# Scores and values of an image transformer taken four heads at a time, with all eight PSUM banks dealt by one table

### What is the reference?

```python
h = patches(images) @ W.T + b                      # 64 images, 196 tokens, 192 channels
n = layernorm(h)
q, k, v = qkv(n)                                   # 12 heads of 16
attn = q * hd**-0.5 @ k.T
bias = take_along_axis(q * hd**-0.5 @ rpe_w, buckets, axis=3)
h = h + (softmax(attn + bias) @ v) @ proj_w.T + proj_b
n = layernorm(h)
scores = sigmoid(n @ router_w.T)                   # top 2 of scores + balance_bias
hid = square(relu(n @ w1[e]))                      # every expert e, and w_fc_sh
h = h + shared + sum_e combine[e] * (hid @ w2[e])
```

### Which lines change?

Scores and values are issued for four heads at once, one in each group of 32 rows or columns: scores at every fourth half step and values two half steps later, where before a unit's scores and the values of another unit stood in every second half step. Heads 0, 2, 4, 6, then 1, 3, 5, 7, then 8, 10, 9, 11 form a four, in both images alike. All eight banks are dealt by a table that models when each use begins and ends and takes the bank that is free the longest. Three kinds of task move: two transposes by a half step (with the first value product), and the split of the first expert weights from half steps 1 to 7 to half steps 9, 11, ... 21; one load of the second pair's patches goes ahead of the attention weights. The attention output of an image is copied out in two copies of 128 rows where it was three of 64, and two clearings of `o` go. Waits for the scores, the second product and the output become waits on the banks' own counts.

```diff
-HEADS_OF = ({0: ((0, 2), (1, 3), (4, 6), (5, 7), (8, 10), (9, 11)),
-             1: ((4, 6), (5, 7), (0, 2), (1, 3), (8, 10), (9, 11))})
+FOUR_HEADS = ((0, 2, 4, 6), (1, 3, 5, 7), (8, 10, 9, 11))
...
-SCORE_BANKS, RING_BANKS = 3, 3
+BANKS = 8
...
-LN1_LATER, XN1_LATER, XT_LATER = 12, 13, 14
-QK_LATER, V_LATER = (17, 19, 21, 23, 25), (15, 24)
+LN1_LATER, XN1_LATER, XT_LATER = 12, 13, 15
+QK_LATER, V_LATER = (17, 19, 21, 23, 25), (16, 24)
...
-INV_AT, INV_T_AT, PROJ_AT, LN2_AT, XN2_AT, X2T_AT = -1, 1, (3, 3), 4, 5, 6
+INV_AT, INV_T_AT, PROJ_AT, LN2_AT, XN2_AT, X2T_AT = -1, 1, (3, 3), 4, 5, 7
...
-FC_LOW_AT = tuple(1 + i for i in range(7))
+FC_LOW_AT = tuple(9 + 2 * i for i in range(7))
...
+def bank_table():
+    until = [float(FIRST - BANKS + n) for n in range(BANKS)]
+    uses, fulls, table = [0] * BANKS, [0] * BANKS, {}
+    def take(key, start, end):
+        b = min(range(BANKS), key=lambda n: until[n])
+        until[b] = max(end, until[b], start)
+        uses[b] += 1
+        fulls[b] += key[0] not in ("out", "y")
+        table[key] = b, uses[b], fulls[b]
+    for h in range(FIRST, LAST):
+        if h % 4 == 2 and 0 <= h // 4 + 1 < FOURS:
+            for e in range(4):
+                take(("sc", h + 2 + e), h, h + e + 0.5)
+        if h % 4 == 0 and 0 <= h // 4 - 1 < FOURS:
+            Q = h // 4 - 1
+            if Q % 3 != 1:
+                take(out_key(Q), h, h + (4.6 if Q % 3 == 0 else 0.6))
+        if 0 <= h < ALL_HEADS:
+            take(("pt", h), h, h + 0.4)
+        for i, task in enumerate(planned(h)):
+            at = h + 0.3 + 0.1 * i
+            if task[0] in ("tok", "qk", "v", "proj", "fc", "logt", "gt"):
+                take(task, at, at + 0.5)
...
+            elif task[0] == "y" and task[3] == 0:
+                last = next(n for n in range(h, LAST) if (*task[:3], HT - 1) in planned(n))
+                take(task[:3], at, last + 1.0)
+    return table
...
+            load_x(1, 0)
             load(attn_loads, attn_w_in)
             load(mask_loads, masks_in)
-            for t in range(TILES):
+            for t in range(1, TILES):
                 load_x(1, t)
...
-                if N // 2 >= PROBT_BUFS // 2:
-                    act.wait_ge(pv_done, N // 2 - 1)
+                if N >= PROBT_BUFS:
+                    act.wait_ge(pv_done, N // 4)
...
+            def scores(Q):
+                pair, img, _ = place(4 * Q)
+                if img == 0:
+                    emptied(pe, "qk", pair, (1, 2, 4)[Q % 3])
+                for e in range(4):
+                    wait_free(pe, "sc", 4 * Q + e)
...
                 for half in range(2):
...
-                    for e in range(2):
...
+                    for e in range(4):
+                        n = place(4 * Q + e)[2]
+                        slot = slice(row_group(n) * SLOT, (row_group(n) + 1) * SLOT)
+                        last = nc.tensor.matmul(psum("sc", 4 * Q + e)[0:HALF, half * TOKENS:(half + 1) * TOKENS],
+                                                queries[slot, buf, Q % 3, rows], k[slot, buf, Q % 3 // 2, keys],
                                                 start=True, stop=True)
...
+            def values(Q):
...
+                for e in range(4):
+                    emptied(pe, "pt", 4 * Q + e)
                 for jt in range(2):
-                    for e in range(2):
...
+                    for e in range(4):
+                        n = place(4 * Q + e)[2]
+                        slot = slice(row_group(n) * SLOT, (row_group(n) + 1) * SLOT)
+                        last = nc.tensor.matmul(psum(*out_key(Q))[slot, 0:TOKENS], v[:, 2 * img + jt, n * SLOT:(n + 1) * SLOT],
+                                                probs_t[:, e, jt, :],
+                                                start=Q % 3 != 1 and jt == 0, stop=Q % 3 != 0 and jt == 1)
...
-                if not odd and 0 <= S + 1 < ALL_UNITS:
-                    scores(S + 1)
-                if not odd and 0 <= S - 1 < ALL_UNITS:
-                    values(S - 1)
-                if 0 <= S < ALL_UNITS:
-                    probs_transposed(2 * S + odd)
+                if at % 4 == 2 and 0 <= at // 4 + 1 < FOURS:
+                    scores(at // 4 + 1)
+                if at % 4 == 0 and 0 <= at // 4 - 1 < FOURS:
+                    values(at // 4 - 1)
+                if 0 <= at < ALL_HEADS:
+                    probs_transposed(at)
```

More of the change, by code:

```diff
@@ L34 @@
 LAST_ROWS = HID - 128 * (HT - 1)
[L35 to L38, removed]
+PAIR_HEADS = 2 * HEADS
+ALL_HEADS = PAIRS * PAIR_HEADS
+FOURS = ALL_HEADS // 4
 WARMERS = 3
@@ L274, in vit_kernel @@
         weights_split, qk_high_ready, fc_high_ready, fc_low_ready = sem("weights_split"), sem("qk_high_ready"), sem("fc_high_ready"), sem("fc_low_ready")
-        ring_full = [sem(f"ring_full_{i}") for i in range(RING_BANKS)]
-        ring_free = [sem(f"ring_free_{i}") for i in range(RING_BANKS)]
+        bank_full = [sem(f"bank_full_{i}") for i in range(BANKS)]
+        bank_free = [sem(f"bank_free_{i}") for i in range(BANKS)]
         h_pb_ready = sem("h_pb_ready")
@@ L318, in vit_kernel, with psum, wait_free @@
                       (b_rt[:], a["b_rt"]), (w_out[:], a["w_out"])]
[L320 to L330, removed]
+        TABLE = bank_table()
+        def psum(*key):
+            return bank[TABLE[key][0]]
+        def wait_free(engine, *key):
+            b, n, _ = TABLE[key]
+            if n > 1:
+                engine.wait_ge(bank_free[b], n - 1)
         def filled(engine, *key):
-            n = RING_NO[key]
-            engine.wait_ge(ring_full[n % RING_BANKS], n // RING_BANKS + 1)
+            b, _, n = TABLE[key]
+            engine.wait_ge(bank_full[b], n)
         def emptied(engine, *key):
-            n = RING_NO[key]
-            engine.wait_ge(ring_free[n % RING_BANKS], n // RING_BANKS + 1)
+            b, n, _ = TABLE[key]
+            engine.wait_ge(bank_free[b], n)
         def full(ins, *key):
-            ins.then_inc(ring_full[RING_NO[key] % RING_BANKS], 1)
+            ins.then_inc(bank_full[TABLE[key][0]], 1)
         def free(ins, *key):
-            ins.then_inc(ring_free[RING_NO[key] % RING_BANKS], 1)
+            ins.then_inc(bank_free[TABLE[key][0]], 1)
         NORMS = [((1, task[1]) if task[0] == "ln2" else (0, task[1]))
@@ L357, in vit_kernel, with hid_unused @@
         GATED_NO = {key: n for n, key in enumerate(key for key in HID_NO if key[1] < RT)}
-        def y_bank(f, b):
-            return SCORE[0] if b and f == PAIRS - 1 else Y
+        def hid_unused(engine, f, j):
+            n = y_order(f, 1).index(j)
+            if n == HT - 1:
+                engine.wait_ge(y_done[1], f + 1)
+            else:
+                engine.wait_ge(y_used, (HT - 1) * f + n + 1)
         block = ctx.enter_context(nc.Block())
@@ L415, in _ @@
             for b in range(2):
[L416 removed]
+                emptied(sp, "y", PAIRS - 1, b)
                 sp.dma_start(out[PAIRS - 1, 2 * b:2 * b + 2].rearrange("i q c -> q i c"),
@@ L444, in bias_of @@
             def bias_of(U):
-                pair, img, u = unit(U)
+                pair, img, _ = place(2 * U)
                 buf = U % TILE_BUFS
-                if u == 0:
+                if 2 * U % HEADS == 0:
                     emptied(pool, "v", pair, img)
@@ L480, in _ @@
             pool.wait_ge(constants_set, 1)
-            pool.memset(plain(w_fc[CHI:128, 1, 1, :]), 0.0)
-            pool.memset(o[64:128, :, 1, 0:TOKENS], 0.0).then_inc(constants_set, 1)
+            pool.memset(plain(w_fc[CHI:128, 1, 1, :]), 0.0).then_inc(constants_set, 1)
             pool.wait_ge(constants_set, 2)
-            pool.memset(o[0:64, :, 1, TOKENS:PT], 0.0).then_inc(constants_set, 1)
-            pool.wait_ge(constants_set, 3)
             for at in range(FIRST, LAST):
-                S, odd = divmod(at, 2)
-                if not odd and 0 <= S + 2 < ALL_UNITS:
-                    bias_of(S + 2)
+                if at % 2 == 0 and 0 <= at // 2 + 2 < ALL_HEADS // 2:
+                    bias_of(at // 2 + 2)
                 for task in planned(at):
@@ L545, in exponentials @@
             def exponentials(N):
-                U, e = divmod(N, 2)
-                pair, img, u = unit(U)
-                n = head_of(U, e)
+                pair, img, n = place(N)
                 for half in range(2):
-                    act.wait_ge(max_ready, 2 * N + half + 1)
+                    if half == 0:
+                        act.wait_ge(max_ready, N + 1)
+                    else:
+                        emptied(act, "sc", N)
                     last = nc.scalar.activation(
@@ L560, in probst_out, with o_out @@
                 filled(act, "pt", N)
-                if N // 2 >= PROBT_BUFS // 2:
-                    act.wait_ge(pv_done, N // 2 - 1)
[L563 to L571, removed]
+                if N >= PROBT_BUFS:
+                    act.wait_ge(pv_done, N // 4)
```

(96 more changed lines are left out.)

133 lines of the change are left out of this document (62 added, 71 removed).

### What did one profiled run look like?

How to read it: one execution, slowest core, us unless ns; L and a number is a source line. 1 busy time by engine, 2 the same in 40 slices (tenths; PEclk the granted TensorE clock), 3 DMA queues, 4 the chain that set the end, 5 groups by cost and what they waited for, 6 DMA issues and landing times.

```text
span 418.0 us, 7657 instructions; the slowest of 8 cores (404.3 to 418.0 us)
## 1 busy us (share of the span) xinstructions
PE 366.3 (88%) x2474; PEld 300.5 (72%) x2474; DVE 211.9 (51%) x923; ACT 203.0 (49%) x657; POOL 213.7 (51%) x473
## 2 busy tenths in 40 slices
PE   6787969789897978999999789999997799796896
PEld 3676846558685757788777677887775678685896
DVE  1252445644675595445586845556682553530222
ACT  1103675547854656567555656664754564020221
POOL 5004899996866486546366874544768300000000
PEclk9968786879998898999999899999999799998899
DMA  6991111001100007200000061000003710003511
GB/s 180 300 307 52 32 30 29 7 24 30 32 0 2 0 3 182 51 2 0 2 2 2 14 204 46 0 2 1 2 2 41 189 35 2 0 2 41 183 39 29
DMA packets 13784, 21.94 MB, mean 52 GB/s; under 512 B 2408, under 2 KB 11056, under 8 KB 13488
## 3 DMA queue, kind: packets, MB, share of 16 engines
q1 hardware_dynamic: 13744, 21.45, 18.8%
HBM read 20.19 MB, written 1.25 MB: 51 GB/s over the span
## 4 chain that ended last, share of the span: by engine, by line
PE 61%; DVE 10%; POOL 9%; issue 8%; ACT 6%; SPq 2%; DMA 2%; POOLq 0%
PE bank L883 17%; PE bank L1047 15%; PE bank L948 7%; PE bank L961 6%; PE bank L978 6%; PE bank L893 5%; ACT probs L552 3%; PE bank L1002 2%; SPq L369 2%; POOL bias_tile L463 2%; POOL own_tile L457 2%; DVE xn L699 2%; DMA x<-in_x 2%; POOL bias_tile L468 1%; POOL rstd L428 1%
## 5 line engine op out<-in xcount | busy, mean ns | idle before, releaser
L552 ACT ACTIVATE probs<-probs,low 98x196 f32<-98x196 f32 x192 | 86.6, 454 | 49.6 <-DVE low L738 49.6
L457 POOL TENSOR_SCALAR own_tile<-ident,diff 98x98 f32<-98x98 f32 x192 | 64.5, 354 | 79.3 <-DVE low L738 63.0
L1047 PE MATMUL bank<-w_out,hid 128*98 128x192 f32 x448 | 94.1, 350 | 10.9 <-ACT hid L601 9.3
L1047 PEld LDWEIGHTS bank<-w_out,hid 128*98 128x98 f32 x448 | 73.5, 176 | 17.1 <-ACT hid L601 12.9
L728 DVE SCALAR_TENSOR_TENSOR bank<-wide_masks,diff,bank 98x140 f32<-98x140 f32 x192 | 60.7, 361 | 41.6 <-PE bank L948 41.4
L563 ACT COPY probs_t<-bank 98x392 f32<-98x392 f32 x96 | 46.4, 483 | 65.0 <-PE bank L961 64.1
L883 PE MATMUL bank<-x2t,w_fc 128*128 128x392 f32 (+1 forms) x280 | 69.5, 380 | 0.0
L738 DVE CUSTOM_DVE_ANT_0 probs<-bank,bias_tile 98x196 f32<-98x196 f32 x192 | 61.1, 354 | 14.0 <-POOL bias_tile L468 13.6
L813 DVE SCALAR_TENSOR_TENSOR hid<-bank,gate 128x392 f32<-128x392 f32 x48 | 27.2, 566 | 79.6 <-PE bank L883 61.3
L463 POOL TENSOR_SCALAR bias_tile<-near_masks,diff 98x112 f32<-98x112 f32 x192 | 65.3, 358 | 0.0
L961 PE MATMUL bank<-ident,probs 98*98 98x98 f32 x384 | 51.5, 265 | 5.0 <-DVE hid L813 3.0
(11 more groups left out here) (93 smaller groups left out, 321.3 us busy)
## 6 DMA issues: line engine op xcount, KB each, us to landing
gate<-gate_rows SPq DMA_DIRECT2D x32, 196.0 KB, 6.4
x<-in_x SPq DMA_DIRECT2D x16, 294.0 KB, 4.3
gate<-gate_rows SPq DMA_DIRECT2D x32, 98.0 KB, 5.9
gate<-in_w_fc SPq DMA_DIRECT2D x1, 1792.0 KB, 9.8
w_out<-in_w_out SPq DMA_DIRECT2D x1, 1344.0 KB
out<-h SPq DMA_DIRECT2D x8, 147.0 KB
hid<-in_w_qk SPq DMA_DIRECT2D x1, 640.0 KB, 8.0
w_tok<-in_w_tok SPq DMA_DIRECT2D x1, 576.0 KB, 3.6
```

Source lines behind the costliest of these rows:

```text
L457: pool.tensor_scalar(own_tile[:, buf, e, half, :], ident[0:HALF, 0:HALF], diff[:, pair % 2, 2 * img + half, at:at + 1], 1.0, ALU.mult, ALU ...
L552: last = nc.scalar.activation(probs[:, N % PROB_BUFS, half, :], probs[:, N % PROB_BUFS, half, :], ACT.Exp, bias=low[:, N % PROB_BUFS, half ...
L1047: last = nc.tensor.matmul(y_bank(f, b)[0:HALF, (t % 2) * C:(t % 2 + 1) * C], hid[:, j, t * HALF:(t + 1) * HALF], w_out[:, j, :], start=n = ...
```

### How fast was the old version?

| what | value |
|---|---|
| time, median of 3 runs | 418.19 us (417.13 to 419.3) |
| profiled execution, its own time | 419.8 us |
| its span, on the slowest core | 418.0 us (cores 404.3 to 418.0) |
| mean granted TensorE clock, that core | 0.918 |
| TensorE busy, products and weight loads | 366.3 us (88%), 300.5 us (72%) |
| VectorE, ScalarE, GpSimd busy | 211.9, 203.0, 213.7 us |
| chain of work that ended last | TensorE 61%, VectorE 10%, GpSimd 9%, ScalarE 6%, issue 8% |

### What was expected?

TensorE was taken to bound the kernel where the change acts; 418.2 - 13.5 (blocks of four heads) - 4 (moved tasks) + 2 (banks) = 402.7 us, predicted as 403 us, between 392 and 416.

### What happened to the run time?

New time over old: 0.9216, so faster.

The kernel after takes 385.94 us (median of four runs, 384.94 to 387.09) against 418.75 us before, a ratio of 0.9216 with a 95% interval of 0.9166 to 0.9266: 32.8 us or 7.8% faster, and 6 us below the range that was forecast.

A forecast was written before the change was run, and what follows sets the result against it.

The forecast's parts named there:

- 13.5 us off for the blocks of four heads: Scores and values on TensorE: 18 of 24 fours, in the last three pairs of images, save 0.75 us each.
- 4 off for the moved tasks: Split of w_fc on GpSimd, 10.1 us, leaves half steps 1 to 7; 4 us counted, as part returns where it lands.
- The direction and the limit: Whole kernel: faster, at a chance of 0.78, with TensorE the bound where the change acts (busy 77.31 of 80 us).
- The charge of 2 us for the banks: Scores need four banks at once, values four transposed tiles; dealing eight banks covers most of it, leaving 2 us of cost.
- The cap of 7.4 us: First pair, 40 to 78 us: TensorE, busy 30.61 us, caps what moving the GpSimd split can bring back at 7.4 us.
- 0.75 us of TensorE's time off each block: Four heads' scores and values: taken between 1.14 us saved at the weight-load floor and about 0.35 if only fill goes.
- weight loads in a row: Nearest floor with four row groups: 1.16 us for score loads and 0.96 for value loads of four heads, 2.12 in all.
- The feared side: Four groups run no faster than two, and score steps wait for banks: about 427 us; chance of slower 0.12.
- waits for a fourth bank: Part of the case for slower: each of the 24 score steps waits some 0.4 us for its fourth bank.

### Why was the prediction too cautious?

The forecast of 402.7 us was a sum: 13.5 us off for the blocks of four heads, 4 off for the moved tasks, 2 on for the banks. Measured were 385.9. The main cause of the measured 32.8 us is not one thing but three of like size. Dealing all eight banks by the table took the kernel from 417.7 us (the kernel before, measured beside it) to 406.0, the moved tasks on top of that to 393.8 (one undisturbed run), and the blocks of four heads to 385.9. The shares depend on the order, as the moved tasks alone gave 7.1 us. Half of the gain is there at the first gates, the issue of the DMA that stores the gates of the first pair of images (152.8 us before, 136.7 after).

- **The direction and the limit were right.** TensorE sets the pace of the later pairs (busy 73.92 of 76.90 us from the second to the third gates without blocks of four), and its time fell.
- **The charge of 2 us for the banks had the wrong sign; this is the step that failed.** The prediction counted four banks at a time for the scores as a cost and the table as something that covers it. With blocks of two the table makes the kernel 11.5 us faster. The ring of three banks, dealt in program order, stopped TensorE ahead of the first gates: a patch product waited 2.29 us for VectorE to empty the bank of another pair's transposes. At the wait the granted clock fell from 1.00, on all eight cores, and the twelve products behind it took 3.24 us instead of 2.12 on core 0. Of 5.0 us of waits on this core between 88 us and the first gates, 0.8 remained, and over nearly that stretch TensorE was busy 52.0 us instead of 56.1 for the same 427 records, at 0.99 instead of 0.93. With three banks kept for the scores and the other five shared, 9.0 us of the gain stood, so most of it is not the scores'. The new order of the heads, the waits on the banks' own counts and one output copy fewer came with the table; what they give by themselves isn't shown. The rows that were read told how busy the engines were from 40 to 78 and from 240 to 320 us, and not what TensorE waited for.
- **The moved tasks were counted as 4 us; alone they gave 7.1** (4.2 to 10.1 by the interval), and on top of the table some 12. Seven splits of 1.4 us stood between the first bias tiles on GpSimd, and every head of the first pair needs its tile. The cap of 7.4 us was taken from TensorE's 30.61 busy us of 38; but those were measured at a granted clock of 0.77. With the moved tasks alone TensorE did 388 records instead of 330 from 30 to 90 us, at 0.94 and 0.89 instead of 0.89 and 0.73. One patch load ahead of the attention weights is in this too (first scores 2.8 us sooner); no run moves it by itself. On the kernel after, putting the split alone back cost some 2 us, within the noise.
- **The blocks of four were counted as 13.5 us and gave 8 to 11; that the two lie so near is luck, as two errors pull against each other.** The estimate took 0.75 us of TensorE's time off each block, held down by weight loads in a row (1.16 us for 16 score loads). Scores and values of four heads went from 3.26 to 1.66 us, so 1.60 us: the loads run side by side as well, and the busy time of all score loads fell from 30.0 to 15.3 us. For 24 blocks that is 38 us of TensorE's time, of which a fifth to under a third arrived, where the estimate let all of it arrive in three of the four pairs of images. The first gates came no sooner with blocks of four than without (136.7 and 135.0 us): GpSimd is nearly full from 40 to 80 us in both (39.33 and 38.67 of 40), and what TensorE saved became waits and a lower granted clock (0.87 instead of 0.91 on core 0 from 20 us to the first gates). In a pair in the middle 7.8 us of TensorE's time went and 3.7 us of the stretch. TensorE then waits for the softmax, mostly ahead of the first gates: on the slowest core its waits for the exponentials rose from 2.0 us before to 14.4 after, those for copied probabilities from 2.1 to 12.2.
- **The feared side didn't come.** Four groups do run faster than two, and waits for a fourth bank don't appear: score products of the kernel after waited 0.3 us in all.

The page "TensorEngine Tiling (Array Packing)" of the Trainium skill says under "Key Properties" that tiles are independent and can load weights and multiply at the same time. The trace agrees: 0.84 us for eight records in two groups, 0.86 for 16 in four.

What stays open: how the gain from the blocks of four would change if GpSimd were faster in the first pair; it wasn't tried. The kernel with blocks of two on the table has one undisturbed time (393.8 us, 7.9 above the kernel after, and 11 above it by the median core), so neither the share of the blocks of four nor that of the moved tasks on the table has an interval.

### What carries over to other kernels?

Read the waits of every stage, not only of the steady one: more than half of this gain lay outside the mechanism that was costed, and half of it ahead of the first gates. A ring of banks dealt in program order makes a product wait for an eviction it has nothing to do with, and here a wait of 2.29 us also cost granted clock behind it; dealing all banks by when each is free is worth a trial by itself. The small products in separate row or column groups cost here what one group's own chain costs, so fill all four groups, and then look for the next wait, as under a third of TensorE's saving came through here.

### What did the runs show of the hardware?

The order of products inside a block of four groups made no difference: with heads 0 and 1 in both halves ahead of heads 2 and 3 the block took 0.87 us, against 0.86 half by half, and the trace shows four in flight 0.04 us after the first in both. Two blocks of eight records back to back would have been 1.68 us; a block alone takes 0.84 with half of the groups idle.

One wait of 2.29 us cost granted clock. With the ring of three banks all eight cores had 1.00 until TensorE stopped for one bank some 25 us ahead of the first gates, and twelve products behind the stop took 3.0 to 4.1 us; with the banks dealt by the table the stop was gone, the clock stayed at 1.00, and the same products took 2.12.
